# The causal mask of the row maxima: a TensorE product, or an add on VectorE in PSUM

### What does this kernel compute?

```python
xn = layernorm(x)                                  # per token
q, k, v = xn @ Wq.T, xn @ Wk.T, xn @ Wv.T          # 16 heads of 16
att = einsum('bhtd,bhsd->bhts', q, k) / sqrt(16)
att = att + triu(full((T, T), finfo.min), k=1)     # causal mask
s = (softmax(att) @ v) @ Wo.T
h = silu(xn @ Wgate.T) * (xn @ Wup.T)              # 704 wide, 8-bit weights with scales
g = silu(h @ Wdown.T)
return x + s * g
```

### What does the change do?

For the first eight pairs nothing changes. From the ninth on, the four mask products are left out; VectorE adds a 128x128 tile (0 on and below the diagonal, -1e38 above) to the diagonal blocks in PSUM, waits for this, and reduces as before. For the third and fourth batch the normalisation `(x - mean) * root` goes to ScalarE, as `x * root + shift`, with one small VectorE operation that computes `shift = -mean * root`. GpSimd makes the new tile at the start.

```diff
 # TensorE, maxima(b, m)
-                        nc.tensor.matmul(ps[:, base + e, c:c + w], qp[part, place(b, half), col, i * P:(i + 1) * P],
-                                         kp[part, place(b, half), col, 0:w], start=(z == 0), stop=False)
-                for r in range(2):
+                        mm = nc.tensor.matmul(ps[:, base + e, c:c + w],
+                                              qp[part, place(b, half), col, i * P:(i + 1) * P],
+                                              kp[part, place(b, half), col, 0:w], start=(n >= LEAD or z == 0),
+                                              stop=(n >= LEAD))
+                for r in range(2 if n < LEAD else 0):
...
 # ScalarE
+            def normalise(b, i):
+                if i == 0:
+                    act_e.wait_ge(shf_done, b - 1)
+                    act_e.wait_ge(xt_ready, KD * b)
+                nc.scalar.activation(xn[:, i, :], xin[:, i, :], ACT.Identity, scale=nw[:, 1, i:i + 1],
+                                     bias=shf[:, i:i + 1]).then_inc(xn_done, 1)
...
                     for kind, of, n in step_units(b, s):
                         unit(kind, of, n)
+                    if b + 2 < B and s >= 16:
+                        normalise(b + 2, s - 16)
...
 # GpSimd
+            nc.gpsimd.memset(tri[:], 0.0).then_inc(pool_step, 1)
+            pool.wait_ge(pool_step, 14)
+            nc.gpsimd.affine_select(out=tri[:], in_=tri[:], compare_op=ALU.is_ge, fill=NEG, base=0,
+                                    pattern=[[-1, P]], channel_multiplier=1).then_inc(consts, 1)
...
 # VectorE
+            def shifts(b):
+
+                if b > 2:
+                    dve.wait_ge(xn_done, TT * b)
+                nc.vector.scalar_tensor_tensor(shf[:], mv[:, :, 0], -1.0, y, ALU.mult, ALU.mult).then_inc(shf_done, 1)
...
 # VectorE, maxima(b, m)
                 both = ps[:, base:base + 2, :]
+                if STEPS * b + m >= LEAD:
+                    if kk < 2:
+                        diag = both[:, :, 3 * P:]
+                        mask = tri[:].rearrange("p (o n) -> p o n", o=1).to_broadcast([P, 2, P])
+                    else:
+                        diag = (both[:, :, 2 * P:].rearrange("p e (a n) -> p e a n", a=2) if kk < 4 else
+                                both.rearrange("p e (a c n) -> p e a c n", a=2, c=2)[:, :, :, 1, :])
+                        mask = tri[:].rearrange("p (o q n) -> p o q n", o=1, q=1).to_broadcast([P, 2, 2, P])
+                    if STEPS * b + m == LEAD:
+                        dve.wait_ge(consts, 3)
+                    nc.vector.tensor_tensor(diag, diag, mask, ALU.add).then_inc(tri_added, 1)
+                    dve.wait_ge(tri_added, STEPS * b + m - LEAD + 1)
                 if kk < 2:
...
-                        if s >= 16:
-                            normalise(b + 2, s - 16)
+                        if s == 16:
+                            shifts(b + 2)
```

More of the change, by code:

```diff
@@ L158, in build @@
         tri2 = sb("tri2", [P, 2, P], BF16)
+        tri = sb("tri", [P, P])
         cn = sb("cn", [P, P])
@@ L166, in build @@
         nwi = sb("nwi", [P, 2, TT], I32)
+        shf = sb("shf", [P, TT])
         sgt = sb("sgt", [P, 3, HT])
@@ L187, in build @@
         gul_done, wol_done, wdl_done, sc_step = map(sem, ("gul_done", "wol_done", "wdl_done", "sc_step"))
-        stats_done, ln_step, xn_done, xt_ready, xhi_done, xlo_done = map(
-            sem, ("stats_done", "ln_step", "xn_done", "xt_ready", "xhi_done", "xlo_done"))
+        stats_done, ln_step, shf_done, xn_done, xt_ready, xhi_done, xlo_done = map(
+            sem, ("stats_done", "ln_step", "shf_done", "xn_done", "xt_ready", "xhi_done", "xlo_done"))
         qk_ready, qhi_done, qlo_done, v_ready, v_done = map(
@@ L195, in build @@
         f_ready, fth_done, u_done = map(sem, ("f_ready", "fth_done", "u_done"))
-        sm_ready, max_done, cn_done, ct_ready, ct_copied = map(
-            sem, ("sm_ready", "max_done", "cn_done", "ct_ready", "ct_copied"))
+        sm_ready, tri_added, max_done, cn_done, ct_ready, ct_copied = map(
+            sem, ("sm_ready", "tri_added", "max_done", "cn_done", "ct_ready", "ct_copied"))
         st_ready, exp_done, mask_done, pv_done, z_copied = map(
```

### Where does the old version spend its time?

How to read it: one execution, slowest core, us unless ns; L and a number is a source line. 1 busy time by engine, 2 the same in 40 slices (tenths; PEclk the granted TensorE clock), 3 DMA queues, 4 the chain that set the end, 5 groups by cost and what they waited for, 6 DMA issues and landing times.

```text
span 347.4 us, 5722 instructions
## 1 busy us (share of the span) xinstructions
PE 307.5 (89%) x2192; PEld 199.3 (57%) x2192; DVE 214.8 (62%) x364; ACT 169.0 (49%) x238; POOL 112.7 (32%) x179
## 2 busy tenths in 40 slices
PE   0696949999799989999999989999999999998754
PEld 0584627666465547667565546767656566664333
DVE  5799763644458986644769986554765665555113
ACT  3544414643356565532566556443476575336710
POOL 4014423301244563101245562100355662013300
PEclk9998987999899999999999999999999999999986
DMA  7856870078860003187660020187750200001201
GB/s 283 231 167 162 197 154 0 10 190 143 187 86 2 2 3 123 25 189 176 170 114 3 0 62 2 45 176 170 189 97 0 64 2 4 0 4 62 63 0 60
DMA packets 21150, 31.40 MB, mean 90 GB/s; under 512 B 2420, under 2 KB 10100, under 8 KB 21124
## 3 DMA queue, kind: packets, MB, share of 16 engines
q1 hardware_dynamic: 20708, 30.39, 36.8%
q10 hardware_dynamic: 416, 0.66, 0.5%
HBM read 20.19 MB, written 10.49 MB: 88 GB/s over the span
## 4 chain that ended last, share of the span: by engine, by line
PE 65%; DVE 16%; DMA 8%; ACT 5%; issue 3%; SPq 1%; POOL 0%; POOLq 0%; DVEq 0%; ACTq 0%
PE ps L336 14%; PE ps L338 11%; PE ps L337 11%; PE ps L500 9%; PE ps L481 7%; PE ps L445 6%; DMA qp<-ctr 5%; PE ps L457 4%; DVE mx L892 2%; DVE mx L890 2%; ACT pt L683 2%; DVE xn L858 2%; DMA qk_scratch<-xr 2%; ACT hid L627 2%; PE ps L508 1%
## 5 line engine op out<-in xcount | busy, mean ns | idle before, releaser
L683 ACT ACTIVATE pt<-ps 128x1024 f32<-128x1024 f32 x80 | 81.9, 1023 | 30.5 <-PE ps L481 30.4
L797 POOL TENSOR_SCALAR_AFFINE_SELECT pt<-pt 128x256 f32<-128x256 f32 (+1 forms) x112 | 48.3, 445 | 135.1 <-ACT pt L683 135.1
L481 PE MATMUL ps<-qp,kp 50*128 50x512 f32 (+3 forms) x256 | 40.9, 377 | 10.0 <-DMA qp<-ctr 7.2
L890 DVE TENSOR_REDUCE mx<-ps 128x2 f32<-128x1024 f32 x32 | 39.0, 1221 | 12.5 <-PE ps L457 12.0
L500 PE MATMUL ps<-pt,vt 128*17 128x256 f32 (+3 forms) x512 | 44.6, 444 | 0.8 <-POOL pt L797 0.8
L783 POOL TENSOR_TENSOR hl<-hid,hh 128x512 fp32r<-128x512 f32 x24 | 31.3, 1304 | 41.7 <-ACT hh L641 41.4
L445 PE MATMUL ps<-kp,qp 48*128 48x512 f32 (+3 forms) x256 | 36.7, 345 | 8.5 <-DVE mx L893 3.2
L777 POOL TENSOR_TENSOR hid<-hid 128x512 f32<-128x512 f32 x24 | 30.7, 1279 | 40.8 <-ACT hid L634 40.6
L336 PE MATMUL ps<-xh,guh 128*128 128x512 f32 x96 | 43.3, 451 | 0.0
L481 PEld LDWEIGHTS ps<-qp,kp 50*128 50x128 f32 x256 | 20.5, 186 | 37.7 <-issue 21.9
L338 PE MATMUL ps<-xh,gul 128*128 128x512 f32 x96 | 38.7, 403 | 0.0
(11 more groups left out here) (101 smaller groups left out, 495.8 us busy)
## 6 DMA issues: line engine op xcount, KB each, us to landing
qk_scratch<-hid SPq DMA_DIRECT2D x24, 256.0 KB
qp<-qk_scratch SPq DMA_DIRECT2D x14, 256.0 KB, 4.8
kp<-qk_scratch SPq DMA_DIRECT2D x14, 256.0 KB, 7.0
qp<-qk_scratch SPq DMA_DIRECT2D x18, 128.0 KB, 5.4
kp<-qk_scratch SPq DMA_DIRECT2D x18, 128.0 KB, 7.4
xr<-in_x SPq DMA_DIRECT2D x4, 512.0 KB, 3.5
out<-xr SPq DMA_DIRECT2D x8, 256.0 KB, 2.3
xin<-in_x SPq DMA_DIRECT2D x3, 512.0 KB, 3.9
```

The lines of the kernel that those rows point to most:

```text
L481: mm = nc.tensor.matmul(ps[:, ST + e, c:c + T - j * P], kp[part, place(b, half), col, j * P:(j + 1) * P], qp[part, place(b, half), col, j ...
L683: nc.scalar.activation(pt[:, 2 * kk:2 * kk + 2, :], ps[:, ST:ST + 2, :], ACT.Exp, scale=SCALE).then_inc(exp_done, 1)
L797: mm = nc.gpsimd.affine_select(out=diag, in_=diag, compare_op=ALU.is_ge, fill=0.0, base=0, pattern=[[0, diag.shape[1]], [1, P]], channel_m ...
L890: mm = nc.vector.tensor_reduce(mg[:, :, kk, 3], both, AX.X, ALU.max, negate=True)
```

### What were the times without the change?

| what | value |
| --- | --- |
| time, median of 2 runs | 345.37 us (345.31 to 345.44) |
| the profiled execution: time, span | 349.35 us, 347.4 us |
| PE, DVE, ACT, POOL busy in the span | 307.5, 214.8, 169.0, 112.7 us |
| PE, DVE, ACT, POOL busy from 190 to 267 us | 74.67, 51.03, 41.14, 27.93 us |
| granted TensorE clock from 190 to 267 us | 1.00 of full speed |
| chain that ended last, by engine | PE 65%, DVE 16%, DMA 8%, ACT 5% |
| of it the mask's products (L457) | 4% |
| of it maxima (L890, L892), normalisation (L858) | 2%, 2%, 2% |

### What happened to the run time?

Slower: a run takes 1.9% more time than it did.

| what | before | after |
| --- | --- | --- |
| time, median | 345.87 us (343.94 to 348.23, 10 runs) | 354.76 us (350.46 to 358.95, 11 runs) |
| ratio to before | | 1.0193, 95% interval 1.0145 to 1.0241 |
| the profiled execution: time, span | 349.35 us, 347.4 us | 357.32 us, 355.6 us |
| PE, DVE busy in the span | 307.5, 214.8 us | 301.6, 246.7 us |

The ratio of 1.0193 is some 6.7 us; its interval lies above 1 and reaches across 1.02. The two profiled executions are both longer than their kernel's median, and their difference (8.2 us) is a little more than that.

The account below looks back on a forecast made before the run. TensorE was taken to bound the kernel; of 20 us at most saved, gains of 4.6 us (third batch), 3 us (each of the first two) and 1 us (last), less 1 us ahead of a DMA, left some 10: 335 us, from 327 to 343.

Parts of the forecast that it names:

- 1.4 us for five pairs, 20 us at most: Mask's four products on TensorE: 1.4 us lost per group of five pairs, in 72 of 80 pairs, 20 us at most.
- 0.22 and 0.32: Mask products' start to next unit's start on TensorE: 0.22 us with one diagonal block per bank, 0.32 us with two.
- the light steps: First steps of each batch, about six of the last: TensorE will wait, as a round lengthens by about 0.4 us.
- those with the roots: Steps where VectorE computes the normalisation's statistics and roots: they will wait, as a round lengthens by about 0.4 us.
- 0.43 and 0.68 us: VectorE's add in PSUM: 0.43 us for 256 elements, 0.68 us for 512, 42 us in all.
- the 0.1 us for the wait: Wait on VectorE between add and reduction: some 0.1 us for each of 72 pairs.
- 3.2 us for one kind of maxima: Before the change, a pair's products waiting for the previous pair's maxima held TensorE five times for 3.2 us.
- 4.6 us: Third batch: about 4.6 us gained.
- to gain 3 us each: First two batches: 3 us gained in each, normalisations leaving VectorE's chain of waits paying for the adds coming on.
- to gain 1 us: Last batch: 1 us gained.
- The way that the prediction named as the strongest against it: Half of the 72 rounds become bound by VectorE: 14 us lost against 10 gained by the others, ending at 349 us.
- 36 of 0.4 us: Rounds that come to be bound by VectorE in the strongest counter-case: 36 times 0.4 us, 14 us lost.

### Why was the prediction wrong?

It forecast 335 us, 10 us less; the kernel took 354.76 us at the median, and by the ratio 1.9%, some 6.7 us, more than before. The direction was wrong: the gain was put too high and the loss too low. In what follows a round is a pair's scores on TensorE, the add and the reduction to maxima on VectorE, and then the next pair's scores, which wait for these maxima.

**The main cause** is the add on VectorE itself, which lengthens the round. Without any mask, and with the normalisation on ScalarE, the kernel took 337.3 us (ratio to before 0.9721); with the adds, and nothing else different, 354.8 us (1.0193). The adds cost 4.7%, 16 us, and what TensorE saves for them is 7 us. In the traces TensorE waits 4.9 us for maxima without the mask, and 14.2 us with the adds.

**What TensorE's products were worth.** The step that failed first is "1.4 us for five pairs, 20 us at most", read from the distance between the start of the mask's products and the start of the next unit. Where TensorE set the pace, a step without the products was 0.12 us (one diagonal block) and 0.24 us (two) shorter, not 0.22 and 0.32: about 0.1 us of that distance did not go away with the products. That is 0.96 us for five pairs and 14 us for 72. And not all of this shows in the time: the kernel with no mask at all was only 2.05%, 7 us, faster than the one with the mask on TensorE and the normalisation likewise on ScalarE. Part of the rest went to the clock: in the trace without the mask TensorE ran at 1.2 GHz for parts of the last batch, and three steps there were 1.8 us longer than with the mask on TensorE.

**What the adds cost TensorE.** This is the step that turned the direction. The prediction let the light steps and those with the roots wait, and gave back 10 of its 20 us for that; the adds took 16, more than the whole gain. The length of one add was right (427 and 695 ns measured, 0.43 and 0.68 us said), and so, roughly, were the 0.1 us for the wait between it and the reduction: 0.034 us pass between the two in all 72 cases, where a reduction that waits for nothing begins 0.084 us before the end of the one ahead of it. What was wrong is the count of steps in which a longer round shows. The price of a wait was taken from TensorE's waits before (3.2 us for one kind of maxima, 5.5 us for all), as if only those rounds were near the limit. But a round that just fits shows no wait at all. In the third batch, with no statistics or roots on VectorE and the clock at 2.4 GHz throughout, five of twenty steps got longer by the mask's move, by 2.1 us, and the other fifteen shorter by 2.7 us: 0.6 us gained. With the 1.5 us that the moved normalisation gave, the batch gained 2.1 us, where the prediction had 4.6 us.

**The first two batches** were to gain 3 us each and lost 2.7 and 1.5 us. The normalisations going off VectorE were to pay for the adds coming on; moved alone, they made these two batches 0.1 us longer and 0.4 us shorter. The adds come there on top of VectorE's roots, in rounds that had little room: the first multiplication of a root step took 0.16 us in each of its four runs free of a GpSimd operation on two tensors and 0.44 to 1.25 us in the eight beside one. It was so in the kernel before, too (up to 1.19 us), so this is what the adds met, and not what they brought. With ten adds of these steps, and the twelve of the last batch, put back on TensorE the kernel took 348.16 us (1.0052), and steps 13 to 16 of these batches took what they take with all masks on TensorE. In the first batch's loss is also the clock: after a wait of 1.41 us in step 14 TensorE was granted 0.58 of its clock from 110 to 114 us, and this step took 6.17 us, against 4.82 us at 2.4 GHz in the second batch.

**The last batch** was to gain 1 us and lost 3.8 us in its first twelve steps. Near its end TensorE has little to do and VectorE has the residual of the batch before; twelve adds in these steps alone, with all others on TensorE, cost 1.8% (1.0103 against 0.9926), and these twelve alone put back on TensorE took 0.9% off the changed kernel (1.0104 against 1.0193). In the changed kernel's trace TensorE's gap there was followed by 1.2 GHz, which added some 1.8 us by my estimate; in the trace with those twelve adds alone the clock stayed at 2.4 GHz in these steps, and the waits alone were 2.3 us.

**The normalisation** was rightly taken as a gain: alone it gave 0.7% (345.5 us). It also brought a wait that the prediction did not have. ScalarE stands for VectorE's shift in step 16, the next exponential behind it, and the step is 2.0 us longer, before 2.5 us come back in the following four.

So the sum, in ratios: 2.05% for the products and 0.74% for the normalisation gained, 4.7% for the adds lost, 1.9% slower; the terms are differences of the same four ratios, so that they add up is no test of them. The way that the prediction named as the strongest against it, that many rounds come to be bound by VectorE, is the one that happened, though with fewer and longer waits: the trace has 20 waits for maxima of 0.7 us on average, where it reckoned with 36 of 0.4 us. That its 14 us of loss are near the measured 16, and its 349 us not far off, is in part luck.

What stays open: how often the half clock comes in the last batch. It was there in both traces with all adds, with the normalisation on either engine, and for a shorter time in the one without any mask; it was absent from those steps in the one with only the last twelve adds. No run here sets it apart from the waits in the median.

### What carries over to other kernels?

An engine that is 62% busy may still have no room for an operation that stands inside a round between two engines: what counts is the length of the round (here products, add, reduction, next products) against the other engine's work in that same step, and not the sum over a batch. Waits that the profile shows are only the rounds that already exceed; list the slack of every round, step by step, before lengthening all of them. And price the removal of a small operation by the distance from the unit before it to the unit after it, with and without it somewhere in the trace, not by the distance between starts.

### What did the runs show of the hardware?

Small VectorE operations between SBUF tiles became up to almost eight times as long when they came beside a GpSimd operation on two tensors that had begun before them, and all of the following ended 0.02 to 0.04 us after it. In the changed kernel's trace the first multiplication of a root step, of 4 elements, took 0.16 us free of one and up to 1.25 us beside one. The subtraction of 16 elements (L949) took 0.17 to 0.18 us in 14 of 16 cases, and 1.13 and 1.14 us in two; the shift of 4 elements took 1.10 and 1.26 us. The normalisation with 256 elements took 406 ns ahead of the steps and had a mean of 1167 ns within them in the kernel before, each time beside one, and ended 0.15 us after it. The statistics (L847), with one SBUF input, took 0.41 to 0.43 us with and without. The Trainium skill, GPSIMD Engine Reference, Specifications, says that GpSimd's SBUF interfaces are shared with VectorE, and that VectorE's instructions with two SBUF inputs or in a mode that uses two ports contend with it. By that rule the subtraction, the shift and the root's multiplication should suffer and the statistics should not; the traces agree.

The Trainium skill, VectorE: DVE Perf Modes, The DRAIN you can't avoid, says that without a semaphore between two consecutive VectorE operations the second can read stale what the first has just written, and that a semaphore or one operation in between removes this. No run here shows stale values. The change has a semaphore between add and reduction, and in this trace the reduction begins 0.034 us after the add's end; the second of two reductions with no wait between them (L929, L930) begins 0.084 us before the first one's end. So I estimate the wait at 0.12 us per pair, some 8.5 us of VectorE's time in all.
